# Loads of all stages issued inside the preceding normalisation, and a bf16 token list, in a two-layer decoder

## The edit

- `load_constants` brings x in four pieces with a semaphore each; the first `layernorm` awaits one piece a turn. A table of zeros is made once.
- `layernorm` takes a function `send` that SyncE runs in its block. Each stage's class gets such a function and no longer has a loading block.
- The set tables go in the normalisation ahead of set attention; the first experts' tables, weights and zeros go in set attention's block, and the store of x to their first sum table goes in their own normalisation.
- In the cross stage the rotary tables are computed behind the normalisation instead of ahead of it. In the last experts the weight loads move from the loading block to the stage's block.
- The first experts' list is built from bf16 tables, one instruction for four choices; ScalarE multiplies the tile table by a code per token tile.
- The two sum tables are read by two queues in four pieces each, and added piece by piece.

```diff
 def load_constants(k):
+            for i in range(NT // LN_TILES):
+                t = slice(LN_TILES * i, LN_TILES * (i + 1))
+                sp.dma_start(k.x[:, t, :], ins["x"].rearrange("b (t p) d -> p (b t) d", p=P)[:, t, :]).then_inc(k.x_loaded[i], 16)
+                if i == 0:
+                    sp.dma_start(k.ident[:, :], ins["c_ident"]).then_inc(k.ident_loaded, 16)
-            sp.wait_ge(loaded, 16 * (B + 3))
...
-def layernorm(k, rows=None):
+def layernorm(k, rows=None, send=None):
+        if send is not None:
+            @block.sync
+            def _(sp):
+                send(sp)
+                if first:
+                    dve.wait_ge(k.x_loaded[i], 16)
...
+class SetTables:
+    def send(self, k, sp):
+        ins = k.ins
+        sp.dma_start(self.tok_i[:, :, :], ins["sets"].rearrange("(t p) k -> p t k", p=P)).then_inc(self.loaded, 16)
+        sp.dma_start(self.iota[:, :], ins["c_iota"][:, 0:CTX]).then_inc(self.loaded, 16)
+        sp.dma_start(self.bq[:, :], ins["w0xb"]).then_inc(self.loaded, 16)
+        sp.dma_start(self.wq[:, :, :], ins["w0xq"].rearrange("(c p) n -> p c n", p=P)).then_inc(self.loaded, 16)
+        sp.dma_start(self.desc[:, :, :], ins["w0xd"].rearrange("(c p) n -> p c n", p=P)).then_inc(self.loaded, 16)
+        sp.dma_start(self.rows[:, :, :], ins["ctx"].rearrange("b n d -> n b d")).then_inc(self.loaded, 16)
...
-def set_attention(k):
+def set_attention(k, tables, weights):
             @block.sync
             def _(sp):
-                sp.dma_start(wq[:, :, :], ins["w0xq"].rearrange("(c p) n -> p c n", p=P)).then_inc(loaded, 16)
...
+                weights.send(k, sp)
...
 class ExpertWeights:
+    def send(self, k, sp):
+        sp.dma_start(self.router[:, :, :], ins["w0r"].rearrange("(c p) n -> p c n", p=P)).then_inc(self.tables_loaded, 16)
...
+        for e in range(E0):
+            sp.dma_start(self.gu[:, e, :].rearrange("p (c n) -> p c n", c=DC),
+                         ins["w0gu"][e].rearrange("(c p) n -> p c n", p=P)).then_inc(self.loaded, 16)
+            sp.dma_start(self.d[:, e, :].rearrange("p (c n) -> p c n", c=2),
+                         ins["w0d"][e].rearrange("(c p) n -> p c n", p=IC)).then_inc(self.loaded, 16)
+        sp.dma_start(self.acc[1][0:T].rearrange("(t p) d -> p t d", p=P),
+                     k.zero[:, 0:D].unsqueeze(1).to_broadcast([P, NT, D])).then_inc(self.stored, 16)
...
+    def send_sums(self, k, sp):
+        sp.dma_start(self.acc[0][0:T].rearrange("(t p) d -> p t d", p=P), k.x[:, :, :]).then_inc(self.stored, 16)
...
 def routed_experts(k, weights):
-        layernorm(k, rows[:, :, 0:D])
+        layernorm(k, rows[:, :, 0:D], lambda sp: weights.send_sums(k, sp))
...
-                for b in range(B):
-                    for q, to in enumerate((k.x[:, TB * b:TB * b + TB, :], rows[:, TB * b:TB * b + TB, 0:D])):
-                        sp.dma_start(to, acc[q][S * b:S * b + S].rearrange("(t p) d -> p t d", p=P)).then_inc(back, 16)
+                for c in range(PARTS):
+                    sp.dma_start(k.x[:, NP * c:NP * c + NP, :],
+                                 acc[0][P * NP * c:P * NP * (c + 1)].rearrange("(t p) d -> p t d", p=P)).then_inc(back[c], 16)
...
+                act.wait_ge(codes_ready, 1)
+                for i in range(NT):
+                    act.wait_ge(tiles_made, i + 1)
+                    if i >= 4:
+                        act.wait_ge(placed, i - 3)
+                    nc.scalar.activation(tile_codes[i % 4][:, :, :], tiles[i % 4][:, :, :], ACT.Copy,
+                                         scale=code[:, i:i + 1]).then_inc(coded, 1)
...
+                for c in range(PARTS):
+                    act.dma_start(rows[:, NP * c:NP * c + NP, 0:D],
+                                  acc[1][P * NP * c:P * NP * (c + 1)].rearrange("(t p) d -> p t d", p=P)).then_inc(back[c], 16)
...
-                    for j in range(TOPK0):
-                        nc.vector.tensor_scalar(lanes[i % 4][:, j, :], iota[:, :], lo[:, i, j:j + 1], None, ALU.is_equal)
-                    for j in range(TOPK0):
-                        last = nc.vector.tensor_scalar(tiles[i % 4][:, j, :], iota[:, 0:TILES], hi[:, i, j:j + 1],
-                                                       ident_row[:, i:i + 1], ALU.is_equal, ALU.mult)
-                    last.then_inc(tiles_made, 1)
+                    nc.vector.tensor_tensor(lanes[i % 4][:, :, :], iotab[:, :].unsqueeze(1).to_broadcast([P, TOPK0, P]),
+                                            lob[:, i, :].unsqueeze(2).to_broadcast([P, TOPK0, P]), ALU.is_equal)
+                    nc.vector.tensor_tensor(tiles[i % 4][:, :, :], iotab[:, 0:TILES].unsqueeze(1).to_broadcast([P, TOPK0, TILES]),
+                                            hib[:, i, :].unsqueeze(2).to_broadcast([P, TOPK0, TILES]), ALU.is_equal).then_inc(tiles_made, 1)
...
-                dve.wait_ge(back, 32 * B)
...
+                for c in range(PARTS):
+                    dve.wait_ge(back[c], 32)
+                    xt = k.x[:, NP * c:NP * c + NP, :]
+                    nc.vector.tensor_tensor(xt, xt, rows[:, NP * c:NP * c + NP, 0:D], ALU.add).then_inc(joined, 1)
...
 def delta_attention(k):
+        layernorm(k, send=send)
...
 def sparse_experts(k, s):
             @block.sync
             def _(sp):
+                for u in range(WB):
+                    s.load(sp, k, u)
                 sp.wait_ge(weighed, 1)
...
 def build(nc, ins, out):
         with ExitStack() as st, k.own_semaphores("_m"):
             weights = ExpertWeights(k, st)
-            set_attention(k)
+            with ExitStack() as st2:
+                tables = SetTables(k, st2)
+                layernorm(k, send=lambda sp: tables.send(k, sp))
+                set_attention(k, tables, weights)
             routed_experts(k, weights)
...
+                def send(sp):
+                    rope.send(k, sp)
+                    weights.send(k, sp)
+                    sp.wait_ge(rope.loaded, 96)
+
+                layernorm(k, send=send)
+                rope.compute(k)
             attention(k, weights, rope, rope)
         with ExitStack() as st, k.own_semaphores(""):
             s = SparseWeights(k, st)
-            layernorm(k, s.rows[:, :, 0:D])
+            layernorm(k, s.rows[:, :, 0:D], lambda sp: s.send(k, sp))
             sparse_experts(k, s)
```

More of the change, by code:

```diff
@@ L116, in load_constants @@
     k.mhalf = k.sb("mhalf", [P, 16])
+    k.zero = k.sb("zero", [P, D + EK])
     k.ps = [k.stack.enter_context(nc.psum_tensor(f"ps{h}", [P, 4, 512], F32)) for h in range(2)]
@@ L128, in load_constants @@
     k.ln_stored = k.sem("ln_stored")
-    loaded = k.sem("const_loaded")
+    k.x_loaded = [k.sem(f"x_loaded{i}") for i in range(NT // LN_TILES)]
+    k.ident_loaded, k.masks_loaded = k.sem("ident_loaded"), k.sem("masks_loaded")
     made = k.sem("const_made")
@@ L145, in _, with send_masks @@
             nc.gpsimd.memset(k.mhalf[:, :], -0.5).then_inc(made, 1)
-            pool.wait_ge(made, 1)
-def layernorm(k, rows=None):
+            nc.gpsimd.memset(k.zero[:, :], 0.0).then_inc(made, 1)
+            pool.wait_ge(made, 2)
+def send_masks(k, sp):
+    sp.dma_start(k.identb[:, :], k.ins["c_identb"]).then_inc(k.masks_loaded, 16)
+    sp.dma_start(k.causb[:, :], k.ins["c_causb"]).then_inc(k.masks_loaded, 16)
+def layernorm(k, rows=None, send=None):
     nc = k.nc
@@ L193, in _ @@
                 pe.sem_inc(k.ln_turned, 1)
+                pe.wait_ge(k.ident_loaded, 16)
             for i in range(turns):
@@ L249, in __init__ @@
         self.loads = 3
[L250 to L256, removed]
+        self.names = names
+    def send(self, k, sp):
+        sp.dma_start(self.wq[:, :, :], k.ins[self.names[0]].rearrange("(c p) n -> p c n", p=P)).then_inc(self.loaded, 16)
+        sp.dma_start(self.wkv[:, :, :], k.ins[self.names[1]].rearrange("(c p) n -> p c n", p=P)).then_inc(self.loaded, 16)
+        sp.dma_start(self.wo[:, :, :], k.ins[self.names[2]].rearrange("(h p) n -> p h n", p=P)).then_inc(self.loaded, 16)
 def attention(k, weights, rope, ctx):
@@ L714, with __init__, sb @@
 IC = I0 // 2
-def set_attention(k):
+class SetTables:
+    def __init__(self, k, st):
+        def sb(name, shape, dt=F32):
+            return k.sb(f"set_{name}", shape, dt, st)
+        self.loaded = k.sem("set_loaded")
+        self.wq, self.bq, self.desc = sb("wq", [P, DC, D]), sb("bq", [P, DC]), sb("desc", [P, DC, CTX])
+        self.rows = sb("rows", [CTX, B, D])
+        self.iota = sb("iota", [P, CTX])
+        self.tok_i = sb("tok_i", [P, TB, 4], I32)
+    def send(self, k, sp):
[7 more added lines that the diff above has]
+def set_attention(k, tables, weights):
     nc, ins = k.nc, k.ins
@@ L722, in set_attention @@
     turns = B // 2
-    loaded, chain = k.sem("set_loaded"), k.sem("set_chain")
+    loaded, chain = tables.loaded, k.sem("set_chain")
+    wq, bq, desc, rows, iota, tok_i = tables.wq, tables.bq, tables.desc, tables.rows, tables.iota, tables.tok_i
```

(203 more changed lines are left out.)

38 lines of the change are left out of this document (7 added, 31 removed).

## The computation

```python
x = x + attention0(norm(x))       # 16 heads, 4 key/value heads, rotary, causal
x = x + set_attention(norm(x))    # top 2 of 64 context rows a token, by a router mask
x = x + experts0(norm(x))         # top 4 of 16 experts, width 224, SiLU gate
x = x + delta_attention(norm(x))  # 16 heads, short convolution, gated delta rule
x = x + cross_attention(norm(x))  # rotary angles from position inputs, q/k RMS norm
x = x + experts1(norm(x))         # top 8 of 48 kept experts, capacity 96 tokens
```

## The kernel as it stood

| what | value |
|---|---|
| median of 3 runs | 4271.22 us (4268.65 to 4274.17) |
| the profiled execution's own time | 4269.09 us |
| its span | 4267.3 us |
| TensorE busy | 3585.1 us (84%) |
| VectorE busy | 2650.5 us (62%) |
| ScalarE busy | 1636.0 us (38%) |
| GpSimd busy | 1412.1 us (33%) |
| granted TensorE clock, mean | 0.919 of full speed |
| joining adds of the first experts' sums, 8 on VectorE | 4.91 us, after 26.49 us of idle time |

### Profiler output for the unedited kernel

The page is one execution under the profiler, slowest core; times in us unless marked ns, Lnnn a source line. Parts: engine busy times, 40 slices in busy tenths (PEclk is TensorE's granted clock), DMA queues, the critical chain, the costliest instruction groups (busy, mean ns, idle before and its releaser), DMA issues. The chain is left out here.

```text
span 4267.3 us, 58183 instructions
## 1 busy us (share of the span) xinstructions
PE 3585.1 (84%) x17680; PEld 2768.9 (65%) x17680; DVE 2650.5 (62%) x7642; ACT 1636.0 (38%) x4202; POOL 1412.1 (33%) x2086
## 2 busy tenths in 40 slices
PE   6999994579947899999999999996499999998355
PEld 4766663455536788888888888885256655565343
DVE  4566663452227888888888888872666666666331
ACT  2344341113314454545555555441244444434121
POOL 0000000028813655555555555551111111111055
PEclk9999997669969999999999999998699999999566
DMA  2000003035520111111111111112000000000356
GB/s 73 0 0 0 0 0 96 17 90 84 84 72 18 39 25 38 25 39 25 41 27 38 37 28 41 23 21 65 1 1 0 0 0 0 0 0 0 93 122 143
DMA packets 221143, 149.99 MB, mean 35 GB/s; under 512 B 117296, under 2 KB 208848, under 8 KB 220400
## 3 DMA queue, kind: packets, MB, share of 16 engines
q1 hardware_dynamic: 195968, 113.58, 10.3%
q0 software_dynamic: 22848, 31.69, 4.5%
q10 hardware_dynamic: 2112, 2.10, 0.1%
HBM read 105.64 MB, written 41.61 MB: 35 GB/s over the span
## 5 line engine op out<-in xcount | busy, mean ns | idle before, releaser
L1870 DVE SCALAR_TENSOR_TENSOR dl_y<-ps,dl_taps,dl_y 128x255 f32<-128x255 f32 (+2 forms) x1536 | 652.4, 474 | 128.0 <-ACT dl_y L1766 123.8
L1601 PE MATMUL ps<-xnT,dl_wkqv 128*128 128x256 f32 x2048 | 541.3, 390 | 28.9 <-DVE dl_lp L1913 24.0
L1601 PEld LDWEIGHTS ps<-xnT,dl_wkqv 128*128 128x128 f32 x2048 | 367.4, 193 | 79.3 <-issue 38.2
L367 POOL TENSOR_TENSOR at_rs<-at_ss,mhalf 128x15 f32<-128x15 f32 x32 | 125.5, 3921 | 745.5 <-DVE at_ss L554 745.5
L1524 POOL TENSOR_TENSOR dl_rn<-dl_n,mhalf 128x4 f32<-128x4 f32 x128 | 173.4, 1354 | 546.3 <-DVE dl_n L1886 546.3
L453 PE MATMUL ps<-at_shared,at_v 128*128 128x256 f32 (+2 forms) x1280 | 316.3, 380 | 4.5
L1766 ACT ACTIVATE dl_y<-ps,dl_taps 128x256 f32<-128x256 f32 x512 | 260.2, 560 | 100.5 <-PE ps L1601 100.5
L429 PE MATMUL ps<-at_kT,at_qT 128*128 128x320 f32 (+2 forms) x1024 | 271.2, 397 | 2.8 <-ACT at_kT L659 2.8
L1542 POOL TENSOR_TENSOR dl_inv_u<-dl_inv_u,dl_inv_tmp 64x30 f32<-64x30 f32 (+14 forms) x480 | 259.9, 541 | 37.6
L453 PEld LDWEIGHTS ps<-at_shared,at_v 128*128 128x128 f32 (+1 forms) x1280 | 211.4, 191 | 89.5 <-issue 64.1
L443 PE MATMUL ps<-ident,at_probs 128*128 128x128 f32 (+1 forms) x1152 | 173.4, 283 | 96.1 <-DVE at_probs L588 92.9
(11 more groups left out here) (347 smaller groups left out, 7833.4 us busy)
## 6 DMA issues: line engine op xcount, KB each, us to landing
dl_grow<-decay_rows SPq DMA_DIRECT2D x128, 128.0 KB, 3.0
sp_wgu<-in_w1gu SPq DMA_DIRECT2D x12, 768.0 KB, 6.4
dl_wkqv<-in_w1kqv SPq DMA_DIRECT2D x16, 512.0 KB, 4.7
delta_diag<-dl_lp SPq DMA_DIRECT2D x512, 8.0 KB, 1.5
dl_diag<-delta_diag_tt SPq DMA_DIRECT2D x512, 8.0 KB, 1.7
moe_wgu<-in_w0gu SPq DMA_DIRECT2D x16, 448.0 KB, 11.6
sp_wd<-in_w1d SPq DMA_DIRECT2D x12, 384.0 KB, 7.6
dl_wo<-in_w1o SPq DMA_DIRECT2D x16, 256.0 KB, 4.0
```

The costliest lines, as they stand in the source:

```text
L1601: last = nc.tensor.matmul(bank(h, m // 2, (m % 2) * S, (m % 2 + 1) * S), wkqv[h][:, c, m * P:(m + 1) * P], k.xnT[:, c, u.seq * S:(u.seq + ...
L1870: last = nc.vector.scalar_tensor_tensor(y[h][:, m, back:S], bank(h, m // 2, (m % 2) * S, (m % 2 + 1) * S - back), taps[h][:, m, KC - 1 - b ...
```

## Expected

The prediction took the seams between stages, paid in full, and the VectorE-bound token list as the cost: 9 + 48 + 20 + 30 + 8 + 11 + 4 = 130 us saved, giving 4,141 us, between 4,120 and 4,165.

## On the chip

New time over old: 0.9696, so faster.

The kernel after takes 4143.48 us (median of 4 runs, 4138.86 to 4150.29), beside 4272.69 us for the kernel before on the same chip. The ratio is 0.9696, with a 95% interval of 0.968 to 0.9711: 129 us, or 3.0%, faster. The profiled execution has a span of 4137.1 us against 4267.3.

What follows compares the result with a forecast made beforehand.

Steps and rivals of the forecast that it cites:

- idle time between stages is paid in full: Seams between stages: every compute engine stands still while one block issues or awaits transfers, so removed seam time counts fully.
- the largest term: Ahead of set attention: TensorE waits 50.7 us for tables queued behind expert weights; sent first under the normalisation, 48 go.
- the start: Kernel start: VectorE, awaiting one quarter of x, begins near 6 us instead of 15.5, so 9 us go.
- the rotary tables: Rotary tables: their inputs cost 20.1 us and now pass under a normalisation of about 18 us; 20 go.
- the last experts: Ahead of the last normalisation: VectorE idles 31.88 us while SyncE issues stores and weights; about 30 go.
- the router: Router: its small tables cost much the same as the decay gates' 6.4 us; some 4 go.
- the sums: Reading of the sums: reading in quarters hides most of the joining adds, 4 us more.
- The decay gates: Decay gates: the small tables there cost 6.4 us; some 4 go.
- The list: First experts' token list: VectorE's work, overlapping to 27 us, becomes 16 in bf16, so 11 go.
- The estimate of 1.0 us for each of its 16 token tiles: Token list: 512 + 316 elements take about 1.0 us a tile, from the last experts' 0.96 us for 768.
- the list to be bound by VectorE: Token list before the change: VectorE sets its time, 16.1 + 13.9 us busy, overlapping to 27.
- the expert weights would cost little under set attention: Set attention, about 71 us long: expert weights now travel under it and need some 55; little of the gain lost.

Runs made afterwards that it cites:

- The computing part put alone into the kernel before: Kernel before plus only the first experts' bf16 list with codes on ScalarE and sums read by two queues in quarters, loads unmoved: 4266.31 us, ratio 0.9967.

## Review

### Why the prediction was right, and where it was not

The prediction added up the gains at the seams between stages and in the first experts' token list to 130 us, so 4,141 us. Measured: 129.2 us and 4143.48 us.

The main cause is that SyncE's issue of loads no longer holds the other engines at the end of a block. In the kernel before, the compute engines did nothing for 33 us while SyncE issued the first experts' weights, and next to nothing for 30 us while it issued the last experts' stores and weights. In the kernel after the first experts' weights pass under set attention at the same 260 GB/s, TensorE's wait ahead of set attention fell from 50.7 to 1.4 us, and VectorE's ahead of the last normalisation from 31.9 to 1.0. Putting back only the issue of the last experts' weights into the preceding block, whose instructions do not use them, cost 9.5 us of idle time in the trace and 15 us, with some 10 of uncertainty, in the measured time.

Point by point:

- The argument that idle time between stages is paid in full held. The eight gains read from the traces, seven in idle seams and one in the token list, sum to 132.5 us; 2 us were lost inside the stages.
- The step that failed is the reason given for the largest term: that TensorE waited 50.7 us because the set tables were queued behind the expert weights, and that tables sent first, under the normalisation, would end that. With the tables sent first and nothing else moved, the kernel was only 11.5 us faster and TensorE still waited 39.7 us, now for the end of the block that issued the weights. With the tables sent only at the head of the stage's own block, ahead of the weights, the wait was 9.4 us. So the order was worth 11 us, the normalisation's cover 8, and the rest, some 30, came with the move of the weights out of a block of their own. The amount, 48 against 49.3, came out right although its reason covers only 11 to 19 us of it: the real change moved the weights too.
- Sized within 2 us: the start, 9 against 10.6; the rotary tables, 20 against 18.8 (TensorE's new wait of 33.9 us there is the old arithmetic in a new place); the last experts, 30 against 30.8; the router, 4 against 4.6; the sums, 4 against 4.1.
- The decay gates gave 2.9 us and not 4: behind the table stood a second wait, for 2 us of memsets and copies on GpSimd, 3.5 us in all.
- The list gave 11.4 us against 11. The estimate of 1.0 us for each of its 16 token tiles held to the digit, since it was taken from the same form at another size. The compare runs at one element in 1.04 ns: (680 - 476) ns for (512 - 316) elements. The Trainium skill, in "VectorE: DVE Perf Modes", section "Rules for kernel authors", holds out twice that rate for a two-operand bf16 instruction with dense operands. These operands repeat their elements, and the trace shows no such gain. In the kernel before, a dense bf16 addition of 768 elements took 0.56 us where the compare of 768 took 0.95, but the two differ in operation too, and no run separates that.
- The same bf16 tables changed TensorE's part of the list, which fell from 27.6 to 7.2 us of busy time, a factor of 3.8, both at a granted clock of 0.50 (1.2 GHz). The Trainium skill, in "FP8 and Floating Point Precision", section "TensorE Precision Notes", gives true fp32 four passes. The factor of 3.8 is near that. The prediction took the list to be bound by VectorE, whose tables took 27.3 us before and 16.0 after; it left out that TensorE's fp32 products took 27.6 us beside them. With VectorE alone made faster the list would have stayed near 27.6 us, an estimate from that row which no run tried; the bf16 tables made both faster.
- That the expert weights would cost little under set attention held. The stage took 69.9 us against 71.5 (first product to the next normalisation's start), and SyncE's last issue ended 20 us before the stage did.
- The computing part put alone into the kernel before gave 14 us, with 5 of uncertainty either way, and in its own trace the list and the reading of the sums gained 15.1. That leaves some 115 to the loads, by subtraction; the six waits that the moved loads shortened read 117 in the traces of the kernels before and after.

What stays open is a few us. Delta attention took 5.5 us longer in the profile after than in that before. Its instructions are the same in the profiles of these two kernels and of the four others that were run, and its time there was 1729.4, 1734.9, 1739.6, 1735.2, 1742.2 and 1740.3 us, with no order that follows the edits; the kernel before had the shortest. TensorE's clock alternates between its two levels in this stage, and by the clock records of the six traces it was at the lower one, 1.2 GHz, for 92, 116, 118, 113, 127 and 121 us of it, in the same order. The stage was longer where more of it ran at the lower level, but for two profiles 0.3 us apart. So the clock goes with the spread; no run sets it, so that it is the cause is not shown, and why the share differed is open.

### What to carry to other kernels

Where all engines meet at the end of a block, count SyncE's issue time in it as work of everybody, and move loads into a block that computes longer than they take to issue; check that the issue ends before the computing does. A wait that names a table need not be cured by sending the table first: look at what SyncE does until the stage's block begins. Gains from idle time between stages may be added up, if behind each removed wait one looks for the next one. Where one engine sets the pace of a loop, look at the busy time of the others in it too: the next limit may lie as close as TensorE's 27.6 us beside VectorE's 27.3.

### What the runs showed of the hardware

The time to issue a load is not fixed. In the kernel before, SyncE's first seven expert weight loads took 0.37 to 0.47 us each, later pairs 2.5 us, with the DMA engines fully busy. A pair is 672 KB, and the later pairs began some 2.6 us apart, so about 265 GB/s were issued where 259 were moved: the later issues kept the pace of the transfers, and by this estimate the 33 us were for the most part transfer time. And an issue can be held by what was sent ahead of it, as the kernel before shows at cross attention (timeline of SyncE), where 8 KB of positions follow 5 MB of weights:

```profile
2969.77 0.46 SPq L256 DMA_DIRECT2D at_wo<-in_w1xo  x1
2970.62 8.57 SPq L2015 DMA_DIRECT2D pos_i<-in_pos  x1
2979.24 0.76 SPq L2015 DMA_DIRECT2D cpos_i<-in_cpos  x1
```

With the small inputs sent first, in the kernel after, the same load is issued in 0.35 us, and the last two of the three weights behind them in about 1 us each:

```profile
2889.81 0.35 SPq L2062 DMA_DIRECT2D pos_i<-in_pos  x1
...
2893.30 1.03 SPq L267 DMA_DIRECT2D at_wkv<-in_w1xkv  x1
2894.37 0.97 SPq L268 DMA_DIRECT2D at_wo<-in_w1xo  x1
```
